# Graph layers on one core: each message gather waits for its own buffer

**Trace summary.** One profiled execution on the slowest core, in us unless ns is written; L12 is line 12 of the kernel. 1 busy time (PEld: TensorE's weight loads), 2 busy tenths in 40 slices (PEclk: granted clock), 3 DMA queues, 4 the chain that ended last, 5 costly groups with the idle time before them and its releaser, 6 DMA issues. The chain is left out here.

```text
span 2256.6 us, 56275 instructions
## 1 busy us (share of the span) xinstructions
PE 2025.5 (90%) x22544; PEld 1794.3 (80%) x22544; DVE 1197.6 (53%) x5030; ACT 552.9 (25%) x1138; POOL 1272.9 (56%) x1579
## 2 busy tenths in 40 slices
PE   1005999999999988999999999999999999999998
PEld 1002888888888877999999989999999989999997
DVE  6886999999999942333333323333333334444444
ACT  3223555555555510111111101111111111111111
POOL 3303355555554507766666547766666377666663
PEclk8555999999999988999999999999999999999999
DMA  3514455565656556666666656666666566666664
GB/s 127 180 65 112 152 188 199 177 211 164 212 162 211 164 218 227 223 218 218 217 217 218 210 197 228 222 217 216 217 218 216 211 222 238 229 230 230 227 231 132
DMA packets 140977, 449.53 MB, mean 199 GB/s; under 512 B 34880, under 2 KB 91328, under 8 KB 131760
## 3 DMA queue, kind: packets, MB, share of 16 engines
q1 hardware_dynamic: 81088, 283.70, 33.5%
q0 software_dynamic: 59632, 162.22, 24.4%
HBM read 350.56 MB, written 95.25 MB: 198 GB/s over the span
## 5 line engine op out<-in xcount | busy, mean ns | idle before, releaser
L1176 POOL DMA_INDIRECT f_msg<-h_dram,f_idx x1216 | 1168.8, 961 | 359.3 <-issue 342.4
L1083 PE MATMUL f_ps_agg<-f_a,hp 128*128 128x256 f16 (+1 forms) x8232 | 1060.0, 271 | 3.6 <-ACT f_sums L1125 3.0
L1083 PEld LDWEIGHTS f_ps_agg<-f_a,hp 128*128 128x128 f16 x8232 | 736.1, 98 | 73.8 <-ACT f_sums L1125 5.7
L1083 PE MATMUL f_ps_build<-f_a,hp 128*128 128x256 f16 (+1 forms) x5096 | 602.6, 269 | 0.0
L1083 PEld LDWEIGHTS f_ps_build<-f_a,hp 128*128 128x128 f16 x5096 | 453.6, 98 | 44.0
L1233 DVE SCALAR_TENSOR_TENSOR f_y<-f_ps_proj,f_c_sum,vec 128x256 f32<-128x256 f32 x196 | 94.3, 481 | 528.0 <-PE f_ps_proj L1032 527.8
L1048 PE MATMUL f_ps_gather<-f_hot_dst,f_msg 128*128 128x64 f16 (+1 forms) x4864 | 349.1, 195 | 23.6 <-DMA f_msg<-h_dram,f_idx 14.3
L1114 ACT ACTIVATE f_a<-f_ps_build 128x392 f16<-128x392 f32 x544 | 270.5, 497 | 307.0 <-PE f_ps_build L1001 293.3
L1048 PEld LDWEIGHTS f_ps_gather<-f_hot_dst,f_msg 128*128 128x128 f16 x4864 | 299.4, 98 | 45.6 <-issue 16.2
L1204 DVE TENSOR_SCALAR f_hot_key<-iota,key_t 128x196 f16<-128x196 f16 x1088 | 298.5, 276 | 27.4 <-PE f_ps_build L1001 24.0
L1206 DVE TENSOR_SCALAR f_hot_lo<-iota,lo_t 128x128 f16<-128x128 f16 x1088 | 283.8, 262 | 0.0
(11 more groups left out here) (127 smaller groups left out, 991.5 us busy)
## 6 DMA issues: line engine op xcount, KB each, us to landing
f_a<-f_a_dram SPq DMA_DIRECT2D x51, 3136.0 KB
f_a_dram<-f_a SPq DMA_DIRECT2D x17, 3136.0 KB
f_msg<-h_dram,f_idx POOLq DMA_INDIRECT x1216
h_dram<-hp SPq DMA_DIRECT2D x147, 128.0 KB
hp<-in_x_dram SPq DMA_DIRECT2D x7, 896.0 KB, 5.6
h_dram<-hp SPq DMA_DIRECT2D x7, 896.0 KB
f_res<-in_x_dram SPq DMA_DIRECT2D x49, 128.0 KB
f_x_dram<-f_res SPq DMA_DIRECT2D x49, 128.0 KB, 1.9
```

Source lines behind the costliest of these rows:

```text
L1083: last = nc.tensor.matmul(self.ps_sums(strip)[:, k, 0:width], self.hp[:, layer % 2, h, part, k * P:(k + 1) * P], self.a_sb[:, b, h, 0:widt ...
L1176: pool.indirect_dma_start(out=self.msg[:, j, :], out_offset=None, in_=self.h_dram[strip.layer], in_offset=bass.IndirectOffsetOnAxis(ap=sel ...
```

**Starting point.**

| What | Value |
|---|---|
| Median of three runs | 2258.66 us |
| The profiled execution's own time | 2259.37 us |
| Its span | 2256.6 us |
| TensorE matmuls busy | 2025.5 us (90%) |
| GpSimd busy | 1272.9 us (56%) |
| 1216 gathers of `f_msg`, busy | 1168.8 us, mean 961 ns |
| 256 additions `f_pace`, busy | 52.8 us |
| GpSimd idle until `f_ps_gather` releases an `f_pace` | 333.4 us |
| GpSimd idle until `h_dram` is stored, three layer starts | 119.4 us, longest 55.8 us |
| Layer 1: rows stored, copy of the indices starts | at 847.16 us |
| Layer 1: first gather starts | at 848.14 us |
| Layer 1: TensorE waits for `f_msg` | 8.5 us, 2 times |

**Task.**

```python
def sage(x, Wl, bl, Wr):
    msg = x[src]
    agg = jax.ops.segment_sum(msg, dst, num_segments=n)
    deg = jax.ops.segment_sum(ones, dst, num_segments=n)
    return agg / jnp.maximum(deg, 1.0)[:, None] @ Wl.T + bl + x @ Wr.T

h = relu(layernorm(x) * gamma + beta)
x = layernorm(x + sage(h, W_l, b_l, W_r))
h = relu(sage(x, W1l, b1l, W1r))
h = relu(sage(h, W2l, b2l, W2r))
out = layernorm(x + sage(h, W3l, b3l, W3r))
```

**Change tried.** Each of the 19 gathers now waits for the TensorE use of its own slot alone, and takes its index column directly from `chunk_src`. The four additions per strip that paced the sets, the copy of the 19 index columns into a buffer and the semaphores of both are left out. The gathers, their order, their slots and their data are the same.

```diff
-SETS = ((0, 5), (5, 10), (10, 15), (15, CH))
...
         def gather(strip):
 
-            b = (strip.odd + 1) % 2
             tiles = strip.layer * (NS - 1) + strip.s - 1
-            nc.gpsimd.tensor_copy(self.idx[:, b, :], sh.chunk_src[:, bass.ds((strip.s - 1) * CH, CH)]
-                                  ).then_inc(self.idx_ready, 1)
-            for r, (start, end) in enumerate(SETS):
-                pool.wait_ge(self.paced, tiles * len(SETS) + r + 1)
-                if r == 0:
-                    pool.wait_ge(self.idx_ready, tiles + 1)
-                wait(pool, self.chunk_done, (tiles - 1) * CH + end)
-                nc.gpsimd.tensor_tensor(self.pace[:, 0:1], self.pace[:, 1:2], self.pace[:, 1:2],
-                                        ALU.add).then_inc(self.paced, 1)
-                for j in range(start, end):
-                    pool.indirect_dma_start(
-                        out=self.msg[:, j, :], out_offset=None, in_=self.h_dram[strip.layer],
-                        in_offset=bass.IndirectOffsetOnAxis(ap=self.idx[:, b, j:j + 1].bitcast(U32), axis=0)
-                    ).then_inc(self.msg_in[j], 16)
+            for j in range(CH):
+                wait(pool, self.chunk_done, (tiles - 1) * CH + j + 1)
+                column = (strip.s - 1) * CH + j
+                pool.indirect_dma_start(
+                    out=self.msg[:, j, :], out_offset=None, in_=self.h_dram[strip.layer],
+                    in_offset=bass.IndirectOffsetOnAxis(ap=sh.chunk_src[:, column:column + 1].bitcast(U32), axis=0)
+                ).then_inc(self.msg_in[j], 16)
...
-        nc.gpsimd.memset(self.pace[:], 0.0).then_inc(self.paced, 1)
         for layer in range(LAYERS):
             pool.wait_ge(self.h_out, 16 * (NT // PT + NT * layer))
```

More of the change, by code:

```diff
@@ L931, in __init__ @@
         self.hot_dst = sb("f_hot_dst", [P, sum(CHUNK_WIDTH)], F16)
-        self.idx = sb("f_idx", [P, 2, CH], I32)
-        self.pace = sb("f_pace", [P, 2])
         self.root_t = sb("f_root_t", [P, 2, KH, P], F16)
@@ L960, in __init__ @@
         self.agg_out = sem("f_agg_out")
-        self.idx_ready = sem("f_idx_ready")
-        self.paced = sem("f_paced")
         self.msg_in = [sem(f"f_msg_in{i}") for i in range(CH)]
```

**Estimate beforehand.** TensorE was taken to bound layers 1 to 3, so no strip shortens; only earlier first gathers at layer starts gain, up to 2.7 us. The sum 2258.66 - 2 was given as about 2256.5 us, range 2250 to 2263.

**Effect.** Slower: a run takes 0.91% more time than it did.

The change makes the kernel slower: 2279.27 us in the median of 8 runs (2274.27 to 2288.89) against 2258.68 us (2254.23 to 2266.04, 8 runs), a ratio of 1.0091 with a 95% interval of 1.007 to 1.0111. The profiled execution has a span of 2280.5 us, where the kernel before had 2256.6 us.

What follows compares the result with a forecast made beforehand.

Steps and rivals of the forecast that it cites:

- Where the bound was read: In layers 1 to 3, TensorE bounds the kernel, busy 350.00 of 350.00 us, with GpSimd busy for 238.11 us.
- The earlier first gather: At each strip's head it may start four chunks earlier; its message is needed some 20 us later, so no strip shortens.
- Additions and copy: On GpSimd, leaving out four additions and a copy saves under half a microsecond per strip and shortens no strip.
- The starts of the layers: In each of three layers the first gather may start about 0.9 us earlier, up to 2.7 us in all.
- The rival on the slow side: A wait before every gather costs 0.3 us more issue, GpSimd becomes the bound, about 2316 us; chance of slower 0.14.

**Why the prediction was wrong.**

**The main cause.** The loss of 20.6 us (2258.68 to 2279.27 us) is made in layer 0, where TensorE also counts the edges with one-hot rows that VectorE makes. With a wait for its own slot, a gather at the head of a strip is issued while SyncE's 3136 KB store of edge counts fills the DMA engines. The gathers pile up, and when the store is done they move together with the three loads of the residual (the rows added to the layer's result) that stand behind the store in SyncE's queue. In one strip followed in both traces, 0.84 MB of gathers moved between the store and the residual's arrival, where it was 0.12 MB before, and the residual arrived 12.9 us after its issue instead of 10.8 us. VectorE waits for it (30.0 us in 14 strips of layer 0 against 7.3 us), the one-hot rows that it makes next come late, and TensorE idles. Two runs show the cause from both ends: with the first five gathers of a strip held back as before, and everything else as changed, the kernel took 2254.01 us; with the early gathers kept and the residual loads issued ahead of the store it took 2237.92 us, against 2236.55 us for the kernel before with the same reordering. By the traces of these two, the early gathers still cost 2.8 us in the 14 strips, of 29.4 us with the residual behind the store.

**Where the bound was read (missed).** The prediction described layers 1 to 3 alone, where TensorE is busy for all of 350 us. That held: it is still 350.00 of 350.00 us. But the changed line runs in layer 0 too. In 14 of its 17 strips VectorE was busy for 482.18 of 514.76 us before, and TensorE waited for its rows, so that waits of VectorE come out nearly whole: 22.7 us more of them went with 21.3 us more of idle TensorE. The 14 strips went from 514.8 to 544.2 us.

**The earlier first gather, put at nothing (the step that failed).** The prediction said that the first gather of a strip may start four chunks earlier and that this changes no strip. It asked only when the message is needed, and there it was right: TensorE waited less for messages than before (9.9 us instead of 14.3 us). It didn't ask what the earlier transfer meets on the DMA engines. The early starts cost some 25 us: 2279.27 us with them, 2254.01 us with the first five gathers held back and everything else as changed. The trace of before had the answer for one strip: the store issued at 461.04 us, the residual right behind it at 461.40, VectorE already waiting 0.20 us for it at 472.17, and the first gather only at 469.67. There was no slack for another 0.7 MB.

The Trainium skill, "DMA: Bandwidth & Descriptors", section "Issuing engines are not separate DMA queues", says that DMAs started by SyncE, ScalarE or GpSimd end up on the same 16 DMA engines and interleave. The trace agrees: 0.44 MB of SyncE's queue and 0.84 MB of GpSimd's moved in the same 5 us.

**Additions and copy (size right, place not settled).** Leaving them out was put at under half a microsecond per strip, hidden behind TensorE, with some 2 us to gain in all, at the starts of the layers. With them left out and the waits of the sets kept, the kernel took 2257.66 us against 2259.51 us, 1.9 us less (by the interval, 0.5 to 6.6 us). So the size fits, though it is near the noise. Where it comes from is not settled: in the one profiled execution the part behind layer 0's last store was 4.1 us shorter (1464.81 to 1460.69), as predicted, but the 14 strips of layer 0 were 6.4 us longer (514.76 to 521.17).

**The starts of the layers (right way, somewhat larger).** Up to 2.7 us was given for earlier first gathers. In the changed kernel TensorE's waits for messages fell by 4.4 us, and the stretch from the last store of edge counts to the end by 6.4 us, in one profiled execution each. Against 29.4 us lost in layer 0 this is little.

**The rival on the slow side (the wrong mechanism).** It expected that a wait before every gather costs 0.3 us more, so that GpSimd becomes the bound, at about 2316 us. In layers 1 to 3 the gap between gathers is 0.30 us as before wherever the slot is already free, GpSimd is busy for 231.68 of 350 us, and the layers did not lengthen. The slowness came by a way that was not among those named.

**The size of the loss.** In the 14 strips of layer 0 the additional 22.7 us of VectorE's waits gave 21.3 us of idle TensorE. The other 8.1 us of the 29.4 us are longer busy time at a granted clock of 0.98 instead of 1.00. The profiled execution of the changed kernel took 2283.23 us, 4.0 us above its median, so that its parts add up to somewhat more than the 20.6 us. That the short stops of TensorE brought the clock down is argued from their coming together: with the first five gathers held back the clock of this stretch was 1.00 again, and TensorE's busy time 498.19 us.

**What to carry to other kernels.**

A finer wait is also an earlier transfer. Before a wait is loosened, look at what the DMA engines carry at the moment the transfer would start, and whether a load that an engine needs soon stands behind a large transfer in a queue. Issue the small load that is needed first ahead of the large store that nobody waits for soon: here that was worth 23 us (2259.51 to 2236.55), more than the change in question cost; most of it came behind the last store, where a second large transfer stood ahead of the residual as well. And read the bound of every stage in which the changed line runs.

**What was not expected of the hardware.**

- A store of 3136 KB moved within about the same 8 us with five gathers issued beside it. In the strip followed, from 471 us, just before the first of them, to 478 us, GpSimd's queue moved 15 packets (0.06 MB) and SyncE's 110 (2.76 MB, some 25 KB each). The gathers were hardly served until the store was over. The Trainium skill, "DMA: Bandwidth & Descriptors", section "Queues, rings and completion order", says that each DMA engine takes turns between queues, one packet at a time. By that rule the long packets of the store would win in bytes, as they did. But the counts of packets as the trace has them, 15 to 110, are far from even turns, and no run here settles why.
- The residual loads of 128 KB each, issued right behind the store, reached VectorE 10.8 us later in the kernel before and 12.9 us after the change, in the strip followed; issued ahead of it they never made VectorE wait in the 14 strips of layer 0.
